# Third layer of a four-layer model computed token-major, and three small edits in its first layer

**Profile.** One profiled execution on the slowest core, in us unless ns is written; L12 is line 12 of the kernel. 1 busy time (PEld: TensorE's weight loads), 2 busy tenths in 40 slices (PEclk: granted clock), 3 DMA queues, 4 the chain that ended last, 5 costly groups with the idle time before them and its releaser, 6 DMA issues. The chain is left out here.

```text
span 2406.9 us, 45397 instructions
## 1 busy us (share of the span) xinstructions
PE 2010.6 (84%) x12706; PEld 1498.3 (62%) x12707; DVE 1707.8 (71%) x4654; ACT 1042.2 (43%) x2112; POOL 1111.8 (46%) x1193
## 2 busy tenths in 40 slices
PE   3999999996799999999917777756899999998994
PEld 2666666664566666669915555645666666666993
DVE  4777787776777777745447868767888888885444
ACT  3333333332366566655523233221454554554663
POOL 1222222222365556545533434333777777775444
PEclk9999999996799999999967888875999999999997
DMA  7200000001100000012220000011000000001224
GB/s 250 97 1 1 1 1 1 1 1 49 41 14 10 12 10 12 10 40 75 74 94 1 1 1 1 1 31 62 10 10 11 11 8 11 10 8 33 72 69 130
DMA packets 43224, 76.57 MB, mean 32 GB/s; under 512 B 8966, under 2 KB 32646, under 8 KB 42118
## 3 DMA queue, kind: packets, MB, share of 16 engines
q1 hardware_dynamic: 29644, 52.97, 6.7%
q0 software_dynamic: 9216, 19.94, 2.5%
q10 hardware_dynamic: 4224, 2.10, 0.3%
HBM read 52.96 MB, written 35.00 MB: 37 GB/s over the span
## 5 line engine op out<-in xcount | busy, mean ns | idle before, releaser
L842 DVE CUSTOM_DVE_ANT_0 psum<-psum,causal_q 128x512 f32<-128x512 f32 (+3 forms) x1024 | 472.6, 521 | 80.6 <-PE psum L1059 75.7
L578 ACT ACTIVATE probs<-psum 128x384 f32<-128x384 f32 (+1 forms) x768 | 347.9, 527 | 197.5 <-PE psum L1083 195.8
L448 POOL TENSOR_SCALAR qm<-q,head_mask 16x512 fp32r<-16x512 f32 x256 | 177.0, 702 | 272.1 <-PE psum L1083 188.1
L1059 PE MATMUL psum<-k,qm 96*128 96x256 f32 (+2 forms) x1024 | 251.5, 352 | 55.3 <-DVE neg_max L842 33.2
L1059 PEld LDWEIGHTS psum<-k,qm 96*128 96x128 f32 x1024 | 172.3, 194 | 114.5 <-issue 29.4
L509 POOL DMA_INDIRECT y_rows<-probs,to_row x160 | 154.9, 968 | 191.5 <-ACT probs L647 165.3
L1083 PE MATMUL psum<-qm,k 128*128 128x256 f32 (+2 forms) x1024 | 228.3, 345 | 0.0
L439 POOL TENSOR_SCALAR qm<-q,head_mask 96x512 fp32r<-96x512 f32 x256 | 187.4, 735 | 73.7 <-DVE q L810 66.9
L1341 POOL TENSOR_TENSOR u_lo<-u,u_hi 128x1152 fp32r<-128x1152 f32 x48 | 127.1, 2649 | 159.0 <-ACT u_hi L1564 157.7
L1103 PE MATMUL psum<-probs,vs 128*32 128x128 f32 (+3 forms) x2048 | 193.8, 452 | 3.9 <-DVE probs L852 3.3
L163 PE MATMUL psum<-xnT_hi,wup_hi 128*128 128x512 f32 x272 | 151.4, 557 | 35.3 <-issue 16.5
(11 more groups left out here) (270 smaller groups left out, 4693.6 us busy)
## 6 DMA issues: line engine op xcount, KB each, us to landing
xs<-sorted SPq DMA_DIRECT2D x84, 144.0 KB
probs<-y_rows SPq DMA_DIRECT2D x32, 256.0 KB, 4.2
wup<-l_wup SPq DMA_DIRECT2D x2, 2048.0 KB, 8.1
wdn<-l_wdn SPq DMA_DIRECT2D x2, 2048.0 KB, 8.2
y_rows<-probs,to_row POOLq DMA_INDIRECT x160, 2.2
stage<-l_wup SPq DMA_DIRECT2D x17, 128.0 KB, 2.4
x_res<-L_attn_x ACTq DMA_DIRECT2D x8, 256.0 KB, 6.9
sorted<-tok,place POOLq DMA_INDIRECT x128, 2.4
```

The lines of the kernel that those rows point to most:

```text
L448: pool.tensor_scalar(qm[96:112, h % QM, :], q4[96:112, gr, :].bitcast(F32), g["head_mask"][96:112, h:h + 1], 1.0, ALU.mult, ALU.mult).then ...
L578: act.activation(probs[:, h % RH, at:at + n], bank[c][:, lo:lo + n], ACT.Exp, scale=float(HD) ** -0.5).then_inc(s["probs"].sem, 1)
L842: dve.tensor_tensor_reduce(src[:, lo:lo + n], src[:, lo:lo + n], g["causal_q"][:, T - n:T], -1.0, 3e38, ALU.add, ALU.min, neg_max[:, h // ...
L1059: last = pe.matmul(out[:, lo:lo + n], qm[0:96, h % QM, i * P:(i + 1) * P], k4[0:96, gr, 0:n], start=lo == 0, stop=True, skip_group_check=True)
```

**Timings so far.**

| | us |
|---|---|
| time before, median of 3 (2411.84 to 2413.01) | 2412.62 |
| the profiled execution, its own time | 2408.7 |
| its span in the profile | 2406.9 |

**Computes.**

```python
# both linear attentions, 16 heads of 8, phi(a) = elu(a) + 1, per head and causal:
num_t = sum_(j<=t) (phi(q_t) . phi(k_j)) v_j ;  den_t = sum_(j<=t) phi(q_t) . phi(k_j)
s = (num / (den + eps)) @ Wo.T + bo                 # first layer: no bo
# first layer, net: sigmoid scores, 8 of 16 experts by score + bias
c = score * chosen ;  c = c / sum(c) * 2.826
g = silu(shared(xn) + sum_e c_e * (silu(xn @ Wg_e.T) * (xn @ Wu_e.T)) @ Wd_e.T)
# third layer, net: absmean() makes a weight -1, 0 or 1
h = gelu(einsum('btd,hd->bth', x, absmean(W_fc)), approximate=False)   # h: 512 wide
h = layernorm(h, ln_w, ln_b)                                           # over the 512
g = silu(einsum('bth,dh->btd', h, absmean(W_proj)))
```

**Modification.** First layer: the router's factor 2.826 moves into the last product of `combine`, which now comes ahead of `raw(b, 1)`; the update is taken by VectorE from bank 0 instead of a ScalarE copy and a GpSimd product; the banks of the queries' products are exchanged, and the last of them follows the update's transposes. Third layer: the products up now put tokens on partitions; mean and variance of the hidden features come from VectorE's statistics instructions; the normalised hidden is transposed by TensorE and copied by ScalarE; the output product, silu and update are feature-major, and the update is transposed back. u_hi goes from GpSimd to ScalarE, all of u_lo to GpSimd; three blocks are divided at once, and a sequence's update is finished within the next sequence.

First layer:

```diff
         linear_tiles(m, sb)
-        m["qkv_at"] = (3, 0, 1, 4)
+        m["qkv_at"] = (3, 1, 4, 0)
...
-                pool.wait_ge(s["gate"].sem, s["gate"].now(b, 1))
-                pool.wait_ge(s["s_t"].sem, s["s_t"].now(b, 1))
-                pool.wait_ge(s["updT"].sem, s["updT"].before(b, 1))
-                pool.tensor_tensor(m["upd"][:, :], m["gate"][:, :], m["s_t"][:, :], ALU.mult)\
-                    .then_inc(s["upd"].sem, 1)
...
-                act.wait_ge(s["s_ps_out"].sem, s["s_ps_out"].now(b, 1))
-                act.wait_ge(s["upd"].sem, s["upd"].before(b, 1))
-                act.activation(m["s_t"][:, :], bank[0][:, :], ACT.Copy).then_inc(s["s_t"].sem, 1)
...
                     route(15)
-                    dve.tensor_scalar(c_scaled[:, :], c_inv[:, :], ROUTE_SCALE, None, ALU.mult)\
-                        .then_inc(s["c_scaled"].sem, 1)
-                    dve.wait_ge(s["c_scaled"].sem, s["c_scaled"].now(b, 1))
                     dve.wait_ge(s["cT_ps"].sem, s["cT_ps"].before(b, 1))
-                    done(dve.tensor_tensor(c_tok[:, :, :], c_raw[:, :, :],
-                                           c_scaled[:, :].unsqueeze(2).to_broadcast([P, NB, E16]),
-                                           ALU.mult))
+                    done(dve.scalar_tensor_tensor(
+                        out=c_tok[:, :, :], in0=c_raw[:, :, :], scalar=ROUTE_SCALE,
+                        in1=c_inv[:, :].unsqueeze(2).to_broadcast([P, NB, E16]),
+                        op0=ALU.mult, op1=ALU.mult))
...
                 chosen_experts()
+                combine()
                 raw(b, 1)
-                combine()
                 if b:
                     new_x(b - 1)
                 linear_vector_phi(dve, s, m, b, 2, bank)
...
                 scaled(b, NE - 1)
                 if b < B - 1:
                     raw(b + 1, 0)
+                dve.wait_ge(s["s_ps_out"].sem, s["s_ps_out"].now(b, 1))
+                dve.wait_ge(s["gate"].sem, s["gate"].now(b, 1))
+                dve.wait_ge(s["updT"].sem, s["updT"].before(b, 1))
+                dve.tensor_tensor(m["upd"][:, :], bank[0][:, :], m["gate"][:, :], ALU.mult)\
+                    .then_inc(s["upd"].sem, 1)
...
                     queries_keys_values(b + 1, 0)
                     logits(b + 1)
-                    pe.wait_ge(s["s_t"].sem, s["s_t"].now(b, 1))
                     queries_keys_values(b + 1, 1)
+                    pe.wait_ge(s["gate"].sem, s["gate"].now(b, 1))
                     queries_keys_values(b + 1, 2)
-                    pe.wait_ge(s["gate"].sem, s["gate"].now(b, 1))
-                    queries_keys_values(b + 1, 3)
                 pe.wait_ge(s["upd"].sem, s["upd"].now(b, 1))
                 for i in range(NB):
                     last = pe.transpose(bank[2][:, i * P:(i + 1) * P],
                                         m["upd"][:, i * P:(i + 1) * P], g["ident"][:, :])
                 last.then_inc(s["updT"].sem, 1)
+                if b < B - 1:
+                    queries_keys_values(b + 1, 3)
```

Third layer, the added code; its `sums`, `divide`, `update` and `new_x` on VectorE are as in the first layer, with `nums` held for all four blocks (update: bank 7 plus bo, times gate), and `up`'s bank is 5 or 6:

```diff
+            def body(b):
                 linear_gpsimd_min(pool, s, m, b, 2)
                 linear_gpsimd_min(pool, s, m, b, 3)
+                linear_u_lo(pool, s, m, b, 0)
                 if b < B - 1:
                     prep_gpsimd(pool, s, m, b + 1)
+                linear_u_lo(pool, s, m, b, 1)
+                pool.wait_ge(s["hid_var_eps"].sem, s["hid_var_eps"].now(b, 1))
+                pool.wait_ge(s["hid_norm"].sem, s["hid_norm"].before(b, NB))
+                pool.tensor_tensor(hid_rstd[:, :], hid_var_eps[:, :], m["minus_half"][:, 0:NB],
+                                   ALU.pow).then_inc(s["hid_rstd"].sem, 1)
+                linear_u_lo(pool, s, m, b, 2)
+                linear_u_lo(pool, s, m, b, 3)
+                if b < B - 1:
...
+            def u_high(b, i):
+                act.wait_ge(s["u"].sem, s["u"].now(b, i + 1))
+                act.wait_ge(s["s_ps"].sem, s["s_ps"].before(b, NB))
+                act.activation(m["u_hi"][:, i, :], m["u"][:, i % 2, :], ACT.Copy)\
+                    .then_inc(s["u_hi"].sem, 1)
+            def gelu(b, i):
+                act.wait_ge(s["up"].sem, s["up"].now(b, i + 1))
+                act.wait_ge(s["hid_norm"].sem, s["hid_norm"].before(b, i + 1))
+                act.activation(hid[:, i, :], bank[hid_bank[i]][:, :], ACT.Gelu)\
+                    .then_inc(s["hid"].sem, 1)
+            def body(b):
+                u_high(b, 0)
+                linear_scalar(act, s, m, b, 2, bank)
+                linear_scalar(act, s, m, b, 3, bank)
+                u_high(b, 1)
+                for i in range(NB):
+                    gelu(b, i)
+                u_high(b, 2)
+                if b < B - 1:
+                    prep_scalar(act, s, m, b + 1, bank[7], "xnT")
+                    prep_scalar(act, s, m, b + 1, bank[7], "xnT_hi")
+                u_high(b, 3)
+                for i in range(NB):
+                    act.wait_ge(s["hidT_ps"].sem, s["hidT_ps"].now(b, i + 1))
+                    act.wait_ge(s["dn"].sem, s["dn"].before(b, 1))
+                    act.activation(hidT[:, :, i, :],
+                                   bank[hid_bank[i]][:, :].rearrange("p (c t) -> p c t", c=4),
+                                   ACT.Copy).then_inc(s["hidT"].sem, 1)
+                act.wait_ge(s["dn"].sem, s["dn"].now(b, 1))
+                act.wait_ge(s["upd"].sem, s["upd"].before(b, 1))
+                act.activation(m["gate"][:, :], bank[7][:, :], ACT.Silu, bias=ffn_bias[:, :])\
+                    .then_inc(s["gate"].sem, 1)
+                if b < B - 1:
+                    act.preload_act_table_set(EXP_LN)
+                    linear_scalar(act, s, m, b + 1, 0, bank)
+                    linear_scalar(act, s, m, b + 1, 1, bank)
+                act.wait_ge(s["oT_ps"].sem, s["oT_ps"].now(b, 1))
+                act.activation(m["oT"][:, :], bank[7][:, :], ACT.Copy).then_inc(s["oT"].sem, 1)
             act.preload_act_table_set(EXP_LN)
...
+            def hidden_stats(b):
+                dve.wait_ge(s["hid_norm"].sem, s["hid_norm"].before(b, NB))
+                for i in range(NB):
+                    dve.wait_ge(s["hid"].sem, s["hid"].now(b, i + 1))
+                    dve.sem_inc(m["passed"], 1)
+                    dve.bn_stats(hid_stats[:, i, :], hid[:, i, :]).then_inc(s["hid_stats"].sem, 1)
+                for i in range(NB):
+                    dve.wait_ge(s["hid_stats"].sem, s["hid_stats"].now(b, i + 1))
+                    dve.sem_inc(m["passed"], 1)
+                    dve.bn_aggr(hid_mean_var[:, i, :], hid_stats[:, i, :])\
+                        .then_inc(s["hid_mean_var"].sem, 1)
+                dve.wait_ge(s["hid_mean_var"].sem, s["hid_mean_var"].now(b, NB))
+                dve.wait_ge(s["hid_rstd"].sem, s["hid_rstd"].before(b, 1))
+                dve.tensor_scalar(hid_var_eps[:, :], hid_mean_var[:, :, 1], LN_EPS, None, ALU.add)\
+                    .then_inc(s["hid_var_eps"].sem, 1)
+            def hidden_norm(b):
+                dve.wait_ge(s["hid_rstd"].sem, s["hid_rstd"].now(b, 1))
+                dve.wait_ge(s["hidT_ps"].sem, s["hidT_ps"].before(b, NB))
+                for i in range(NB):
+                    dve.tensor_scalar(hid_norm[:, i, :], hid[:, i, :], hid_mean_var[:, i, 0:1],
+                                      hid_rstd[:, i:i + 1], ALU.subtract, ALU.mult)\
+                        .then_inc(s["hid_norm"].sem, 1)
+            def update(b):
+                dve.wait_ge(s["s_ps_out"].sem, s["s_ps_out"].now(b, 1))
+                dve.wait_ge(s["gate"].sem, s["gate"].now(b, 1))
+                dve.wait_ge(s["updT"].sem, s["updT"].before(b, 1))
+                dve.scalar_tensor_tensor(out=m["upd"][:, :], in0=bank[7][:, :], scalar=bo[:, :],
+                                         in1=m["gate"][:, :], op0=ALU.add, op1=ALU.mult)\
+                    .then_inc(s["upd"].sem, 1)
+            def new_x(b):
+                dve.wait_ge(s["updT"].sem, s["updT"].now(b, 1))
+                xb = g["x"][:, b * NB:(b + 1) * NB, :]
+                dve.tensor_tensor(xb, xb, bank[7][:, :].rearrange("p (i d) -> p i d", i=NB),
+                                  ALU.add).then_inc(s["x_new"].sem, 1)
...
+            def body(b):
                 linear_vector_phi(dve, s, m, b, 0, bank)
                 linear_vector_u(dve, s, m, b, 0)
                 linear_vector_phi(dve, s, m, b, 1, bank)
                 linear_vector_u(dve, s, m, b, 1)
+                if b:
+                    update(b - 1)
                 linear_vector_phi(dve, s, m, b, 2, bank)
                 linear_vector_phi(dve, s, m, b, 3, bank)
                 if b < B - 1:
                     prep_vector_stats(dve, s, m, b + 1)
+                if b:
+                    new_x(b - 1)
+                linear_vector_u(dve, s, m, b, 2)
+                sums(b, 0)
+                hidden_stats(b)
                 if b < B - 1:
```

(193 more changed lines are left out.)

82 lines of the change are left out of this document (13 added, 69 removed).

**Effect.** Change in run time: -3.7%.

The changed kernel takes 2320.47 us (2319.34 to 2323.87), the kernel before 2412.23 us beside it. The ratio is 0.9631, with a 95% interval of 0.9604 to 0.9657: 92 us less, where 58 were forecast, and 4.5 us under the lower end of the range. The profiled execution has a span of 2319.6 us, 87.3 less than that of before.

What follows compares the result with a forecast made beforehand. In the third layer neither VectorE (32.0 of 42.7 us busy) nor TensorE (31.2) was full; the chain passing between them set the time. 2412.6 - 44 - 14 = 2355 us, 8 times in 10 between 2325 and 2392.

Steps and rivals of the forecast that it cites:

- The third layer, 44 us forecast: Third layer: 37 us a sequence, 5.5 less, over eight sequences 44 us.
- that wait at 4: Third layer, sequence's end: phi of the next sequence follows down, silu, table load, exp and min; 4 us of VectorE idle.
- that the products for mean and variance stood between TensorE's block sums: Third layer, TensorE: these products, 7.4 us a sequence, stood between the block sums and are taken away.
- the statistics and the normalising on VectorE to be as long as the centring and z that go: Third layer, VectorE: added statistics and normalising are of the same size as the centring and z removed.
- The 31 us that were forecast for VectorE: Third layer: VectorE needs about 31 us a sequence after the change, against 32.0 busy before.
- The first layer, 14 us forecast: First layer: c_scaled and TensorE's wait go, raw(b, 1) comes later; 1.8 us a sequence, 14 us.
- the product c_scaled: First layer: this 128x4 product takes 2.42 us in all eight sequences and goes.
- That the update on VectorE gives nothing: First layer: the update on VectorE falls into idle time and gives nothing more.
- The fourth layer, nothing forecast: Fourth layer: no term in the forecast, whose sum counts only the third and first layers.

**Why the time fell further than forecast.**

The forecast was 2355 us, a fall of 58 (third layer 44, first 14), with a range down to 2325. It fell by 92 us, to 2320.5. The profiled executions differ by 87.3 us, and the four layers make that up: 20.7, 2.2, 47.2 and 17.3 us.

**The third layer, 44 us forecast: right in size, 47.2 measured.** It is the main cause of the result: with the new third layer alone the kernel took 2346.1 us, and 47 us of its gain lie in that layer. The forecast put a sequence at 37 us instead of 42.7; it is 36.8. What shrank is VectorE's waiting, from 9.8 to 6.1 us a sequence; its own work fell by 1.8 us, from 32.4 to 30.7. In the kernel before, it waited 2.8 us a sequence for TensorE's products for the variance, 2.8 us around the update of x at the sequence's end, and 1.8 us for the first part of u (u_hi) from which it made the second, u_lo; these three waits are gone. In exchange it waits 4.4 us before phi of the next sequence, behind the product down, silu, a table load, exp and min; the forecast had put that wait at 4.

The forecast's reason, that the products for mean and variance stood between TensorE's block sums (the sums of u over the tokens, which VectorE waits for), is borne out in part: when 32 passes, 3.6 us, were put back on TensorE ahead of the last block sum in each sequence, the layer took 36.1 us longer and the kernel 2360.5 us. In the new order a microsecond of TensorE there costs a sequence 1.2 us. That is shown for the new order; what the products had cost in the old one, and what the update within the next sequence and the moved u_lo give by themselves, stands in the waits above but was not tried.

One step of this layer was wrong, and luck hid it. The forecast took the statistics and the normalising on VectorE to be as long as the centring and z that go. They take (9.8 + 1.6 + 16.7) / 4 = 7.0 us a sequence, centring and z took (9.9 + 4.4) / 4 = 3.6. About 2.3 of these 3.4 us come from one normalising product a sequence that takes 2.8 us instead of 0.53, beside GpSimd's u_lo. The division of three blocks at once, which the forecast did not price, gave 2.4 us back (9.6 us in four sequences instead of 19.2). The 31 us that were forecast for VectorE (30.7 measured) do not follow from the terms that were named, 32.0 - 2.9 = 29.1.

**The first layer, 14 us forecast: the term was too small, 20.7 measured.** The forecast gave the product c_scaled, a VectorE product of 128x4 elements that TensorE waited for, 2.4 us a sequence and took back about 0.6 because the product raw, which TensorE's next products need, comes later, behind the router's weights. A sequence fell by 2.75 us, from 64.95 to 62.2. The delay cost TensorE next to nothing: the wait for the late raw was 0.18 us in the sequence read, and the wait for the weights, 18.8 us in all, went whole. With the product taken apart again and the weights behind raw, and all else as changed, the layer ended 24.1 us later than in the changed kernel and the kernel took 2342.1 us. That the update on VectorE gives nothing, as forecast, agrees with this run: with that update in place its first layer ended 3.4 us later than before, and the changed first layer by itself ended within a stretch of 3.3 us in four kernels. The 0.3 us a sequence between the product's 2.4 and 2.75 was not split further.

**The fourth layer, nothing forecast: this is the step that failed, 17.3 us measured.** The forecast took a layer whose source is untouched to be as long as before. VectorE's program of the fourth layer holds a loop of 326 instructions with six passes. Before, it began at VectorE's instruction 3353, counted in its program; the edits added 55 instructions ahead of it, 8 in the first layer and 47 in the third, and it begins at 3408. At the old place its code was fetched again after each branch back to the loop's start: 29 packets of the instruction queue fall into the five passes behind a branch, VectorE stood 2.1 to 2.4 us at each of the five, and each of these passes was 3.3 to 4.6 us longer than the 62.0 us that it takes now. At the new place 4 packets fall into them and VectorE does not stop. With nothing but 55 semaphore increments added to VectorE's program the kernel before took 2393.6 us instead of 2412.3, and its fourth layer 768.4 us instead of 785.9; with 73 added, the changed kernel took 2341.6 us, its fourth layer 787.1. That is inside the forecast's range: it is these 17 us that carried the time out of it. This is no merit of the change, but chance: the next edit may lose it again.

The sign of it could be seen in the trace of the kernel before: VectorE's waits with the releaser "issue" ahead of a product of the fourth layer, 10.9 us in five times in the stretch of 1690 to 2100 us, and 90 packets on an instruction queue. Whether the shift would help or harm could not be read from the source.

The Trainium skill, Runtime: NRT & Kernel Launch, "Instruction fetch mechanics", says that a taken branch to code that is no longer in an engine's small instruction memory forces a fetch before execution goes on; the traces agree, with 2.1 to 2.4 us a branch. The same section gives the refill as 16 KiB, 256 instructions. Here the packets of queue q14 are 0.74 MB / 90 = 8.2 KB before, half of that, and those of q8 0.82 MB / 50 = 16.4 KB. By the page's 16 KiB for 256 instructions, 8.2 KB are an estimated 128 instructions, which is why a shift of 128 from the old place was taken for the second test, and it gave the old behaviour; the measurement decides.

Second layer: 2.2 us less. Its own code is untouched, and in four kernels with the same first layer it took between 679.2 and 682.3 us, so this is within what it varies.

**What to carry to other kernels.**

An edit ahead of a loop moves the loop's code, and that alone was worth 17.5 and 18.5 us here, 0.8 to 0.9% of the time: before a difference in a layer that nobody touched is explained by anything else, compare the length of the passes of its loop, look for "issue" waits at the branch back and for more packets on the instruction queue, and shift the code by some tens of harmless instructions. Take the gain of such an edit layer by layer from the two traces, and test it with the loop at the same place. A sum that comes out right can hold two steps that are wrong by the same amount, so check the terms too. And where engines hand work to each other, price a product on TensorE by whether it stands between two waits, not by TensorE's share of busy time: 3.6 us of passes cost 4.2 us in a layer where TensorE was busy 70% of the time.

**What the runs showed of the hardware.**

A VectorE loop of 326 instructions was fetched again in each pass when it began at instruction 3353 or 3481, and kept when it began at 3400 (new third layer, old first), 3408 or 3416 (router's edits undone). Each pass fetched again cost 3.3 to 5.0 us, of which the stop at the branch is 2.1 to 2.4 us. Why some of these places are kept and others not stays open.

A VectorE product of 128x4 elements took 2.4 us in each of 8 sequences, while GpSimd's product u_lo ran. The kernel before, GpSimd and then VectorE, at one of them:

```profile
308.04 2.62 POOL L1341 TENSOR_TENSOR u_lo<-u,u_hi 128x1152 fp32r<-128x1152 f32 x1 [1.72 <-ACT u_hi L1564]
```

```profile
308.05 0.18 DVE L1700 RECIPROCAL c_inv<-c_sum 128x4 f32<-128x4 f32 x1
308.26 2.42 DVE L1702 TENSOR_SCALAR c_scaled<-c_inv 128x4 f32<-128x4 f32 x1
```

The small product ends 0.02 us after GpSimd's, and so it is in all eight sequences; the reciprocal of the same size beside it takes 0.18 us. The Trainium skill, SBUF — State Buffer, "SBUF: two separate sides", says that VectorE in a two-port mode and GpSimd hold a shared port pair for a whole instruction and that the other blocks; the trace agrees. So does the new kernel's normalising product in the third layer:

```profile
L2138 DVE TENSOR_SCALAR hid_norm<-hid,hid_mean_var,hid_rstd x32: 534/536/2858, 1267.3 to 1530.0; 128x512 f32<-128x512 f32 x32
```

The 23 of the 32 that ran beside no GpSimd instruction took 0.53 to 0.54 us. The first of each of the first seven sequences began 0.1 us after a u_lo and took 2.8 us; the last sequence has one of 2.86 us and one of 1.18. No run moved either product away from GpSimd's.

A granted clock of 0.97 instead of 1.00 over a sequence of the first layer cost nothing that could be measured: 65.0 us in both.
